# q and k made once for a whole batch row and spread to their heads by DMA, in place of one making for each unit

### What does this kernel compute?

```python
x = x + attn_a(layernorm(x), w_qkv, w_out)      # x is (16, 256, 128)
x = x + ffn(layernorm(x), ...)
x = x + attn_b(layernorm(x), ln_gamma, ln_beta, W_qkv, b_qkv, W_proj, b_proj)
x = x + ffn(layernorm(x), ...)
# each attention:
q, k, v = split(x @ w_qkv)                      # 16 heads of 8
att = softmax(q @ k.T * 8 ** -0.5)              # attn_a: causal mask first
y = (att @ v) @ w_out
```

### What does the change do?

q and k of units 0, 1 and 8 (counted over both phases) are still made by `make_qk`. For every batch row and phase `make_all` now makes q and k of all 16 heads in six matmuls; ScalarE and VectorE write the high and low parts to `hl`. SyncE's queue writes them to a DRAM scratch tensor, three copies of each row (`bounce`, four DMAs), waits for that, and reads them back so that each head's rows stand where its mask would have left them (`spread`, five DMAs) in `km_spread` and `q_spread`; the rest of `km_spread` is cleared once by GpSimd. Units 2 to 7 and 9 to 15 read these tiles. The maxima are written by VectorE straight, negated, into `mw`, which is now float32r and 128 columns wide; `turn_max` writes 128 partitions of alternating halves of a bank. TensorE's order is new and comes from a table, `plan`; the matmuls of zeros between the units are gone. `times_v` is split in its two halves of keys.

```diff
+MADE = (0, 1, UNITS)
+BOUNCES, SPREADS = 16 * 4, 16 * (HG + 1)
+COPIES = 3
+HIGH_AT, LOW_AT = (slice(0, 2), slice(0, 3, 2)), (2, 1)
...
+    S["scratch"] = nc.dram_tensor("scratch", (NB * 2, 2, COPIES * P, T), F32).ap()
...
+    def clear_spread(b, groups):
+
+        pool = nc.gpsimd
+        pool.wait_ge(S["max_rowed"], 1)
+        for g in groups:
+            last = pool.tensor_copy(S["km_spread"][:, b, g, :, :], S["max_row"][:].unsqueeze(2).broadcast_to([P, HG, T]))
...
+    def make_all(B, bank=TAIL):
+
+        pe, b = nc.tensor, B % NB
+        wh, wl = S["wallh" + phase(B)], S["walll" + phase(B)]
+        pe.wait_ge(S["xlr"], B + 1)
+        if b == 0:
+            pe.wait_ge(S["high_all_" + phase(B)], 1)
+            pe.wait_ge(S["low_all_" + phase(B)], 2)
+        if bank is TAIL:
+            pe.wait_ge(S["vxr"], B)
+            pe.wait_ge(S["xtr"], B + 1)
+        for n in (1, 0):
+            part = bank[:, n * T:(n + 1) * T]
+            pe.matmul(part, wh[:, n], xh[:, b, :], start=True, stop=False)
+            pe.matmul(part, wl[:, n], xh[:, b, :], start=False, stop=False)
+            last = pe.matmul(part, wh[:, n], xl[:, b, :], start=False, stop=True)
+        last.then_inc(S["gen_all"], 1)
...
         t, heads, keys = pieces(B)[j]
-        if j == 0:
-            pe.wait_ge(S["lo"], 2 * u + 2)
-            pe.wait_ge(S["kmr"], u + 1)
-        if heads.stop == HG:
-            pe.wait_ge(S["kmr2"], u + 1)
+        if made(u):
+            if j == 0:
+                pe.wait_ge(S["lo"], 2 * MADE.index(u) + 2)
+                pe.wait_ge(S["kmr"], MADE.index(u) + 1)
+            if heads.stop == HG:
+                pe.wait_ge(S["kmr2"], MADE.index(u) + 1)
+        elif j == 0:
+            pe.wait_ge(S["spread"], SPREADS * (B + 1))
         if n == 0:
             pe.wait_ge(S["consts_h"], 1)
         wait(pe, S["red"], n - 2)
         cols = (heads.stop - heads.start) * keys
         m = MX[n % 3][:, 0:cols]
-        last = pe.matmul(m, qk[0:SL, g, 0, t * P:(t + 1) * P], km[0:SL, g, heads, 0:keys], start=True, stop=True)
+        last = pe.matmul(m, queries(u)[0:SL, t * P:(t + 1) * P], masked_keys(u)[0:SL, heads, 0:keys], start=True, stop=True)
         if causal(B):

             on_diagonal = m.rearrange("p (i k) -> p i k", k=keys)[:, :, t * P:(t + 1) * P]
...
     def turn_max(B, g):
         pe, u = nc.tensor, G * B + g
-        pe.wait_ge(S["mr"], u + 1)
-        wait(pe, S["mrow"], u)
-        for t in range(2):
-            last = pe.matmul(TR[SL:P, t * P:(t + 1) * P], mw[:, u % 2, t, :], ident, start=True, stop=True)
+        if u == 0:
+            pe.wait_ge(S["consts_r"], 1)
+        pe.wait_ge(S["red"], piece_number(B, g, len(pieces(B)) - 1) + 1)
+        wait(pe, S["mrow"], u - 1)
+        for t in range(2):
+            last = pe.matmul(turned(u)[:, t * P:(t + 1) * P], mw[:, u % 2, t, :], S["ident_r"][:], start=True, stop=True)
         last.then_inc(S["mt"], 1)
...
-        dve.reduce_max(rmax[:, u % 2, t, heads], MX[n % 3][:, 0:cols].rearrange("p (i k) -> p i k", k=keys), AX).then_inc(S["red"], 1)
-
-    def spread_maxima(B, g):
-
-        dve, u = nc.vector, G * B + g
-        dve.wait_ge(S["red"], piece_number(B, g, len(pieces(B)) - 1) + 1)
-        wait(dve, S["mt"], u - 1)
-        o = mw[:, u % 2, :, :].rearrange("p t (i e) -> p t i e", e=DH)[:, :, :, 0]
-        dve.tensor_scalar(o, rmax[:, u % 2], -1.0, None, ALU.mult).then_inc(S["mr"], 1)
+        out = mw[:, u % 2, t, SL:P].rearrange("p (i e) -> p i e", e=DH)[:, heads, 0]
+        dve.tensor_reduce(out, MX[n % 3][:, 0:cols].rearrange("p (i k) -> p i k", k=keys), AX, ALU.max, negate=True).then_inc(S["red"], 1)

     def keep_causal_dve(B, g):
...
+    def bounce(B):
+
+        sp, b = nc.sync, B % NB
+        for low, at, ready in ((0, HIGH_AT, "hi_all"), (1, LOW_AT, "lo_all")):
+            sp.wait_ge(S[ready], B + 1)
+            for n in (1, 0):
+                rows, part = scratch[B, n].rearrange("(p j) t -> p j t", j=COPIES), hl[:, b, n, low, :].bitcast(F32)
+                if low:
+                    sp.dma_start(rows[:, at[n], :], part).then_inc(S["bounced"], 16)
+                else:
+                    sp.dma_start(rows[:, at[n], :], part.unsqueeze(1).broadcast_to([P, 2, T])).then_inc(S["bounced"], 16)
+        sp.wait_ge(S["bounced"], BOUNCES * (B + 1))
+
+    def spread(B):
+
+        sp, b, g = nc.sync, B % NB, first_spread(B)
+        sp.wait_ge(S["spread_cleared"], {0: 1, 1: 3}.get(B, 4))
+        wait(sp, S["spread"], SPREADS * B)
+        if B >= NB:
+            sp.wait_ge(S["st"], HG * G * (B - NB + 1))
+        rows = scratch[B, 1].rearrange("(g i e) t -> i e g t", g=G, i=HG)
+        for i in range(HG):
+            e = COPIES * DH
+            sp.dma_start(km_spread[e * i:e * (i + 1), b, g:, i, :].bitcast(F32), rows[i][:, g:, :]).then_inc(S["spread"], 16)
+        rows = scratch[B, 0].rearrange("(g r) t -> r g t", g=G)
+        sp.dma_start(q_spread[0:SL, b, g:, :].bitcast(F32), rows[:, g:, :]).then_inc(S["spread"], 16)
...
+    ahead_at_start = {
+        0: [(1, 0), (1, 1), (1, 2)],
+        1: [(1, 0), (1, 1), (1, 2)]}
+    plan = {
+        0: {0: ([], [], [(2, 0)], []),
+            1: ([(2, 1)], [(2, 2)], [(3, 0)], []),
+            2: ([(3, 1)], [(3, 2)], [], []),
+            3: ([(4, 0), (4, 1)], [(4, 2)], [(5, 0)], []),
+            4: ([(5, 1)], [(5, 2)], [(6, 0)], [(6, 1)]),
+            5: ([(6, 2)], [(7, 0)], [(7, 1)], []),
+            6: ([(7, 2)], [], [], []),
+            7: ([], [], [], [])},
+        1: {0: ([(1, 3)], [], [(2, 0)], []),
+            1: ([(2, 1)], [(2, 2), (2, 3)], [(3, 0)], []),
+            2: ([(3, 1)], [(3, 2), (3, 3)], [], []),
+            3: ([(4, 0), (4, 1)], [(4, 2), (4, 3)], [(5, 0)], [(5, 1)]),
+            4: ([(5, 2)], [(5, 3)], [(6, 0)], [(6, 1)]),
+            5: ([(6, 2)], [(6, 3)], [(7, 0)], [(7, 1)]),
+            6: ([(7, 2)], [(7, 3)], [], []),
+            7: ([], [], [], [])}}
+
+    def piece(p, unit, j):
+        return NB * p + unit // G, unit % G, j
...
-            b, pieces = B % NB, att.piece_count(B)
-            att.scores(B, g, 0)
-            if u == 0:
-                busy(6, 2)
-            att.scores(B, g, 1)
-            if u == 2:
-                att.scores_for_max(*n1, pieces - 1)
+            (B, g), n1, back = (ahead(p, u, n) for n in (0, 1, -1))
+            m = plan[p][u]
+            maxima(p, m[0])
+            att.scores(B, g, 2)
+            if back:
+                att.times_v(*back, 0)
             if u == 5:
                 att.turn_o(B - 1)
-            if u == 2:
-                att.make_qk(*made_inside(p, u))
-            if n2 and u:
-                att.scores_for_max(*n2, 0)
-                att.scores_for_max(*n2, 1)
-            if u == 0:
-                att.turn_x(B + 1)
-            att.scores(B, g, 2)
+            if u == 6:
+                att.turn_y(B - 1)
+            maxima(p, m[1])
+            att.scores(B, g, 3)
             if n1:
                 att.turn_max(*n1)
-            if u == 0:
-                busy(6, 2)
-                att.make_qk(*made_inside(p, u))
-            if u == 5:
-                att.turn_y(B - 1)
-            if b == 0 and g == 2:
-                att.make_v(B + 1)
             if back:
-                att.times_v(*back)
-            att.scores(B, g, 3)
-            if made_at_end(p, u) and u > 1:
-                att.make_qk(*made_at_end(p, u))
-            if u == 0:
-                att.scores_for_max(*n2, 0)
-                busy(6, 2)
-                att.scores_for_max(*n2, 1)
-            if n2:
-                for j in range(2, pieces):
-                    if u == 5 and j == pieces - 1:
...
+                att.times_v(*back, 1)
+            if p and u == 1:
+                att.turn_x(B + 1)
+            if u == (2, 3)[p]:
+                att.make_v(NB * p + 1)
+            if n1:
+                att.scores(*n1, 0)
+            maxima(p, m[2])
+            if u == 6:
+                att.project(B - 1)
+            if n1:
+                att.scores(*n1, 1)
+            if p and u == 1:
+                att.make_all(B + 1)
+            maxima(p, m[3])
+            if u == UNITS - 1:
+                ff.turn(0)
+                ff.layer1(0)
+                ff.gate_layer(0, 0)
+
+        def first_scores(p):
             B = NB * p
...
             att.scores(B, 0, 0)
-            att.make_qk(B, 2)
+            maxima(p, m[:1])
             att.scores(B, 0, 1)
+            maxima(p, m[1:])
...
         att.turn_x(0, att.MX[2])
         busy(6, 3)
         att.make_qk(0, 0, banks[0])
+        att.make_all(0, att.ST[0])
+        for j in range(3):
+            att.scores_for_max(0, 0, j)
+        att.make_qk(0, 1, banks[1])
+        att.make_v(0)
         busy(6, 2)
-        att.make_qk(0, 1, banks[1])
-        busy(6, 4)
-        att.make_v(0)
-        att.scores_for_max(0, 0, 0)
-        att.scores_for_max(0, 0, 1)
-        first_maxima(0)
```

(126 more changed lines are left out.)

376 lines of the change are left out of this document (139 added, 237 removed).

### What does the profiler show before the change?

The page is one execution under the profiler, slowest core; times in us unless marked ns, Lnnn a source line. Parts: engine busy times, 40 slices in busy tenths (PEclk is TensorE's granted clock), DMA queues, the critical chain, the costliest instruction groups (busy, mean ns, idle before and its releaser), DMA issues.

```text
span 160.7 us, 2797 instructions; the slowest of 8 cores (159.2 to 160.7 us)
## 1 busy us (share of the span) xinstructions
PE 142.6 (89%) x959; PEld 88.0 (55%) x959; DVE 116.7 (73%) x304; ACT 92.2 (57%) x221; POOL 65.0 (40%) x115
## 2 busy tenths in 40 slices
PE   6589997999999989999949995999999898989880
PEld 2156666677666654464436483687776545446230
DVE  5784967648855549788996979787996606875992
ACT  8244296768866753361543483887885693445330
POOL 7412046495535751303862433042370220189600
PEclk9977999999999996999996599999999999999999
DMA  6710000000000000000000000000000000000011
GB/s 106 235 49 0 0 0 4 2 0 8 0 0 0 4 0 0 0 4 0 0 2 0 0 0 0 4 0 0 6 0 0 0 4 0 2 0 4 2 30 33
DMA packets 1678, 2.01 MB, mean 13 GB/s; under 512 B 128, under 2 KB 1280, under 8 KB 1664
## 3 DMA queue, kind: packets, MB, share of 16 engines
q1 hardware_dynamic: 1664, 1.83, 4.5%
HBM read 1.57 MB, written 0.26 MB: 11 GB/s over the span
## 4 chain that ended last, share of the span: by engine, by line
PE 64%; DVE 17%; ACT 9%; issue 4%; DMA 3%; POOL 1%; SPq 1%; DVEq 0%
PE ps L223 9%; PE ps L362 8%; PE ps L413 7%; PE ps L394 6%; PE ps L375 5%; DVE rmax L570 4%; DMA const_in<-const 3%; PE ps L737 3%; ACT probs L495 2%; PE ps L391 2%; PE ps L767 2%; PE ps L335 2%; PE ps L331 2%; PE ps L332 2%; PE ps L390 2%
## 5 line engine op out<-in xcount | busy, mean ns | idle before, releaser
L570 DVE TENSOR_REDUCE rmax<-ps 128x2 f32<-128x512 f32 (+1 forms) x56 | 36.6, 687 | 10.4 <-PE ps L366 5.1
L495 ACT ACTIVATE probs<-ps 128x384 f32<-128x384 f32 (+1 forms) x64 | 33.3, 542 | 14.6 <-PE ps L391 7.5
L223 PE MATMUL ps<-zeros_h 128*128 128x512 bf16 x103 | 34.1, 440 | 1.4 <-POOL zeros_h L156 1.4
L647 POOL TENSOR_TENSOR km<-qk,const_in 96x512 fp32r<-96x512 f32 (+1 forms) x13 | 16.0, 1234 | 35.1 <-DVE qk L551 18.2
L362 PE MATMUL ps<-km,qk 96*128 96x512 f32 x56 | 23.3, 469 | 1.7 <-DVE qk L551 1.5
L257 POOL TENSOR_TENSOR rstd<-veps,minus_half 128x2 f32<-128x2 f32 x8 | 5.8, 722 | 35.2 <-DVE veps L252 35.1
L413 PE MATMUL ps<-probs,vx 128*32 128x256 f32 (+1 forms) x256 | 17.8, 358 | 0.0
L223 PEld LDWEIGHTS ps<-zeros_h 128*128 128x128 bf16 x103 | 9.4, 111 | 10.4 <-issue 5.9
L394 PE MATMUL ps<-qk,km 128*128 128x256 f32 x64 | 13.8, 313 | 0.7 <-ACT probs L495 0.7
L656 POOL TENSOR_SCALAR_AFFINE_SELECT probs<-probs 128x256 f32<-128x256 f32 x30 | 11.4, 406 | 6.5 <-ACT probs L495 6.4
L394 PEld LDWEIGHTS ps<-qk,km 128*128 128x128 f32 x64 | 10.3, 192 | 6.0 <-ACT probs L495 2.3
(11 more groups left out here) (147 smaller groups left out, 282.8 us busy)
## 6 DMA issues: line engine op xcount, KB each, us to landing
wf_in<-weights_f SPq DMA_DIRECT2D x1, 436.0 KB, 6.3
wb_in<-weights_b SPq DMA_DIRECT2D x1, 389.0 KB, 6.8
X<-x_in SPq DMA_DIRECT2D x2, 128.0 KB, 3.9
wa_in<-weights_a SPq DMA_DIRECT2D x1, 256.0 KB, 4.6
y_out<-X SPq DMA_DIRECT2D x2, 128.0 KB, 1.9
const_in<-const SPq DMA_DIRECT2D x1, 194.5 KB, 4.7
```

The lines of the kernel that those rows point to most:

```text
L223: nc.tensor.matmul(S["ps"][0:rows, bank, :], S["zeros_h"][:, 0:rows], S["zeros_h"][:], start=True, stop=True)
L495: act.activation(probs[:, u % 2, i, 0:cols], ST[i % 2][:, 0:cols], ACT.Exp, scale=scale).then_inc(S["ex"], 1)
L570: dve.reduce_max(rmax[:, u % 2, t, heads], MX[n % 3][:, 0:cols].rearrange("p (i k) -> p i k", k=keys), AX).then_inc(S["red"], 1)
L647: pool.tensor_tensor(km[0:SL, g, 0:n, :], qk[0:SL, g, 1, :].bitcast(F32).unsqueeze(1).broadcast_to([SL, n, T]), S["const"]["head_rows"][0: ...
```

### How fast was the old version?

| | |
|---|---|
| time, median of 3 runs | 163.4 us (162.35 to 163.44) |
| span of the profiled execution (the slowest core of it) | 160.7 us |
| spans of the 8 cores | 159.2 to 160.7 us |
| busy TensorE | 142.6 us (89%) |
| busy VectorE | 116.7 us (73%) |
| busy ScalarE | 92.2 us (57%) |
| busy GpSimd | 65.0 us (40%) |
| share of TensorE in the chain that ended last | 64% |
| mean granted TensorE clock, this core | 0.957 |
| moved by DMA | 2.01 MB |

### Did it help?

The kernel now needs 18.3% more time.

The changed kernel took 193.5 us (median of 4 runs, 192.88 to 194.93) beside 163.4 us for the kernel before (162.35 to 163.59). The ratio is 1.183, with a 95% interval of 1.176 to 1.191. In some executions of any of these kernels one die, or both, show a lower clock and a longer time; the medians here are over all executions, the ratios and their intervals over the others.

A forecast was written before the change was run, and what follows sets the result against it. The prediction took TensorE to bound both attentions: 163.4 us, less 10.5 us of work, plus 9 us of waits for the DRAM trip, about 162 us. It predicted 162.0 us, between 156 and 169 us with 8 chances in 10.

The forecast's parts named there:

- Less work on TensorE: Both attentions: makings counted 5 us, turning the maxima 4.5 us, matmuls of zeros 1 us; about 10.5 us less.
- 1.3 us for makings that lie where VectorE's maxima end last: Both attentions: thirteen makings go (9.1 us), four come (2.8 us); 6.3 us less, of which 5 us were counted.
- Matmuls of zeros taken out: On TensorE: they fill waits for the most part, so removing them was counted as 1 us saved.
- The trip: One batch row's q and k out to DRAM and back: 9 to 10 us in all, an estimate.
- three waits of 3 us: TensorE waiting for spreads: about 3 us each at units 2 and 4 of attention a and unit 4 of b.
- the 9 us of the forecast: Sum of TensorE's expected waits for spreads in both attentions, given back against the 10.5 us saved.
- the strongest rival: Slower trip, 13 us, adding 3 us at each of three waits, then fallen clock: 171 us; slower by over 1%, 0.35.

The follow-up runs named there:

- early spreads: Changed kernel, but three of four spreads read the first batch row's scratch rows as soon as tiles are free; only attention a's first trip is waited for: 183.8 us.

### Why was the prediction wrong?

The forecast was 162 us, 156 to 169; the kernel took 193.5 us. The main cause is that the change starves TensorE in the two attentions, and that its clock falls for long stretches after the waits: on the slowest core the mean clock was 0.78 in attention a and 0.67 in attention b, for 1.00 and 0.99 before. Two things starve it: the trip of q and k through DRAM, which lies on the path in attention b, and a new order in which a unit's last maxima are made right before they are turned. With three of the four trips taken off the path (their units then read the q and k of another batch row) and that distance widened by one place, the kernel took 171.3 us, 22.3 of the 30.1 us lost. With matmuls of zeros in the remaining waits at both starts as well it took 166.5 us.

**Less work on TensorE, 10.5 us forecast: the step that failed.** The forecast took TensorE to be full before and after, so that work taken from it comes off the time. The work did shrink: at full clock the turning of the maxima takes 0.26 to 0.37 us for 0.56, and makings at 0.7 us each are gone. But the changed order left only one quarter of a unit's scores, about 0.5 us, between its last product for the maxima and their turning. A reduction of 0.69 us and its hand-overs then stand open in 12 of 16 units, for some 0.55 us of idle TensorE in most of them and for 1.2 us in one. At full clock a unit of attention a took 4.5 us before and 4.5 after, so the whole gain went into that wait. With each product one place earlier, and the trips away, a unit took 4.0 us and the kernel 12.6 us less than with the trips away alone. With the zeros at both starts too, the slowest core went from its first turning to its last in 30.1 us in attention a and 32.2 in b, for 33.1 and 35.5 before. So 6.3 of the 10.5 us are there once three of the trips, the tight order and the low clock are gone, and the changed kernel, at full clock in attention a, showed 0.3 us of it (32.8 us). The forecast took off 1.3 us for makings that lie where VectorE's maxima end last, but looked at the old order for that and not at the distance between producer and consumer in the new one.

**Matmuls of zeros taken out, counted as a gain of 1 us: the wrong sign.** Most of them did fill waits, as the forecast said, but filling waits is worth more than the matmuls cost. After idle times of 2.0, 1.2 and 0.5 us at the start of attention a, the slowest core of the changed kernel stood at half clock until about 44 us. It went from the first turning to the last in 39.3 us, and the five cores at full clock took 32.8 us, so the clock cost 6.5 us there. With the spreads early, 15 zeros put into those waits kept all eight cores at full clock from 27 to 46 us, and the kernel fell by 4.4 us (183.8 to 179.5). Zeros at both starts gave 4.7 us with the wider order (171.3 to 166.5). The Trainium skill, TensorE: Matmul & The Clock Gate, Part 1, says that the throttled clock is the default and activity releases it. These traces agree: 1.00 on all eight cores with the zeros, and without them 0.55 on two of eight in the changed kernel and 0.50 to 0.73 on six of eight with early spreads.

**The trip, 9 to 10 us each: about right in length, wrong in place.** From the issue of the low parts to the use it measured 7.6 and 8.6 us, and from the first store 11.9 and 9.5 us; in the longer one the stores of the low parts waited for VectorE. The forecast set three waits of 3 us, two in attention a. The trace has none in a, where on the slowest core the last spread of the first trip was issued at 19.8 us and its first use stands at 27.0 us, and 28.7 and 41.6 us for the second; it has two in b, 3.2 and 2.3 us on the slowest core, at unit 1 and unit 4. Nothing was forecast at unit 1. With the trips away the kernel gained 9.7 us in the tight order and 16.9 us in the wide one, in part because a faster TensorE only waits longer (6.8 us at worst, for 3.3) and in part because the products of unit 4 could move too. That 9.7 us is close to the 9 us of the forecast is luck: it came from two waits of 5.5 us together, at other places, and from what hangs on them.

**Fallen clock, kept for the strongest rival.** The forecast put it at nothing in its sum and tied it to a slower trip, 171 us, and even there priced only the waits (162 and three times 3). It came with a trip of about the expected length, and after waits on VectorE as well: with three trips off the path and no wait for a spread left, the mean clock in attention b was still 0.72 on the slowest core. Holding the clock up in the second trip's wait with zeros (43 in attention b), the trips left in place, moved the kernel by only 1.2 us to 192.3 us: from the making to the use it took 11.2 us without the zeros and 12.0 us with them, as the last of them ended after the spread had landed. So in that wait the trip, and not the clock, sets most of the time. A smaller number of zeros was not tried; by how far these overran the landing, the clock is worth some 2 to 3 us there, an estimate.

**What the forecast left out.** It priced only the two attentions. On the slowest cores the changed kernel lost 31.2 us, 6.2 in attention a, 17.0 in b and 8.0 elsewhere: 2.5 us before the first turning, 3.3 between the attentions and 2.2 behind the second. No experiment brought these back on the slowest core; with trips, order and zeros mended they still came to 9.4 us (2.8, 3.3 and 3.3), against the 6.3 us won in the attentions. The slowest core's span stays 3.1 us longer by that than before, and the kernel's time 3.3 us.

**What stays open.** Of those 9.4 us the trace shows a wait of 2.5 us of TensorE for GpSimd at the end of attention a, since the projection of the first batch row stands one unit later; that was not tried by a run. Of the 12.6 us of the wider order, the distance alone gives 3.1 us in attention a, by cores at full clock (32.8 and 29.7 us). In attention b, where the slowest core went from 43.9 to 34.1 us, idle time and clock were not separated. All trips but the first were taken off the path together, so that no run prices one of them alone.

### What carries over to other kernels?

Before crediting removed work, find in the new program order how far each producer stands ahead of its consumer on the bounding engine; a reduction of 0.69 us placed just ahead of its use cost the kernel 12.6 us with what the clock lost by it, more than thirteen removed makings at 0.7 us could give. Matmuls of zeros in short waits are part of the schedule and go last, after the waits themselves. A round trip through DRAM of 8 us needs two units of 4 us of other work in front of its first use, an estimate from these numbers. And two causes that starve the same engine must be undone together: undone alone, the order gave 5.4 us and the trips 9.7 us, 15.1 us in sum, and both together gave 22.3 us.

### What was not expected of the hardware?

One program at the same time of its run gave its cores different clocks for long. In the changed kernel, from 27 to 46 us, core 0 and core 4:

```profile
27.00:46.00 19.00, 16.45 (x133) 10.15 (x135) 8.32 (x14) 9.56 (x21) 8.53 (x22) 1.00 0.20 43
```

```profile
27.00:46.00 19.00, 18.09 (x89) 10.41 (x88) 5.81 (x9) 6.21 (x14) 6.99 (x18) 0.55 0.17 43
```

Core 4 is busy 95% of the window and stays at half clock until about 44 us; core 0 idles more and keeps full clock. The two cores' spans differ by 7.9 us (184.0 and 191.9), and the slowest core is the metric. The idle times of core 4 just before were 2.0, 1.2 and 0.5 us, and those of core 0, which kept its clock, 1.6, 1.2 and 0.5 us. So after several short waits in a row the clock fell on some cores and not on others, and a TensorE at half clock that looked full did not get it back for 16 us.
